# Attention scores for two heads at a time on 64-row tiles, with the second mask product 64 columns wide

### What is the reference?

```python
k = concatenate([k_img, k_word], axis=1); v = concatenate([v_img, v_word], axis=1)
scores = einsum('bhqd,bhkd->bhqk', q, k) / sqrt(8)
scores = where(kj <= qi + 1, scores, -10000.0) + mask
attn = softmax(scores, axis=-1)
out = einsum('bhqk,bhkd->bhqd', attn, v)
```

### What does the change do?

Each head's rows (3 for the maximum, 48 of data, 3 of mask) now fit in 64 partitions. Even heads of a group lie in rows 0 to 63 of qr and kr and odd heads in rows 64 to 127, so both tiles are half as large. A score product takes one 64-row half of the array, and the two heads of a pair follow each other on different halves and in different PSUM banks. A half holds only 64 rows of an identity, so a mask takes two products: one 128 columns wide, one 64 columns wide. Mask rows and zero rows are stored once with the data rows in DRAM, in place of separate loads for each group. In pass A the blocks t = 0 and t = 1 of all four heads share one piece and one DVE reduction; in pass B the key blocks 1 and 3 share a unit (11 units per group become 10).

```diff
-MASK_ROW = 64
-MAX_ROW = 96
+HALF = P // 2
+PAIRS = G // 2
+MAX_ROW = 0
+DATA_ROW = 3
+MASK_ROW = DATA_ROW + ROWS
-IMG = 32
+IMG = 64
...
+    out = [(0, [(j, 0)]) for j in range(G)]
+    out += [(1, [(j, 1), (j, 3)]) for j in range(G)]
+    out += [(2, [(2 * pair + i, 2) for pair in range(PAIRS)]) for i in range(2)]
...
-            qr = sb("qr", [P, SLOTS, G, S], BF16, at)
-            kr = sb("kr", [P, SLOTS, G, IMG + S], BF16, at)
+            qr = sb("qr", [P, SLOTS, PAIRS, S], BF16, at)
+            kr = sb("kr", [P, SLOTS, PAIRS, IMG + S], BF16, at)
...
-                for i in range(2):
-                    j = 2 * hp + i
-                    to = a_bank(("score", n, t, hp))[:, i, :]
-                    mm(to[:, 0:n_keys], qr[:, n % SLOTS, j, t * P:(t + 1) * P],
-                       kr[:, n % SLOTS, j, IMG:IMG + n_keys], start=True, stop=False)
-                    ins = mm(to[:, t * P:n_keys], identb[:, :], causal_a[:, :], start=False, stop=True)
+                to = a_bank(("score", n, t, pair))
+                for pr in range(PAIRS) if t < 2 else (pair,):
+                    at = n_keys * pr if t < 2 else 0
+                    for i in range(2):
+                        rows = slice(HALF * i, HALF * (i + 1))
+                        mm(to[:, i, at:at + n_keys], qr[rows, n % SLOTS, pr, t * P:(t + 1) * P],
+                           kr[rows, n % SLOTS, pr, IMG:IMG + n_keys], start=True, stop=False,
+                           tile_position=(HALF * i, 0), skip_group_check=True)
+                    for part in range(2):
+                        for i in range(2):
+                            rows = slice(HALF * i, HALF * (i + 1))
+                            turn, cut = part ^ i, HALF * part
+                            ins = mm(to[:, i, at + t * P + cut:at + n_keys], turned[rows, HALF * turn:HALF * turn + P],
+                                     causal_a[rows, turn, cut:], start=False, stop=(part == 1),
+                                     tile_position=(HALF * i, 0), skip_group_check=True)
...
+            def store_consts():
 
                 for m in range(3):
+                    sp.dma_start(k_rows_d[:, ROWS + m].rearrange("b h t -> b h t"),
+                                 mpart[:, m:m + 1, :].broadcast_to([B, H, IMG + S])).then_inc(masked, 16)
+                for b in range(B):
+                    sp.dma_start(q_rows_d[b, 0:DATA_ROW],
+                                 zero_row[:, :].rearrange("p (o t) -> p o t", o=1).broadcast_to([3, H, S])
+                                 ).then_inc(masked, 16)
...
             store_parts(0)
+            sp.wait_ge(mask_ready, 1)
+            store_consts()
             sp.wait_ge(filled, 2)
             sp.wait_ge(trimmed, 1)
-            sp.wait_ge(mask_ready, 1)
-            load_mask(0, 0, SLOTS, masked)
+            sp.wait_ge(masked, 16 * (3 + B))
             rows_stored(0)
             load_rows(0)
```

More of the change, by code:

```diff
@@ L90, with spans @@
 NU = len(UNITS)
+NC = 3
+def spans(k):
+    out, at = [], 0
+    for j, kc in UNITS[k - 1][1]:
+        out.append((j, kc, at))
+        at += S - kc * P
+    return out, at
 P_RING = 8
@@ L106, in sem @@
             return ctx.enter_context(nc.semaphore(name))
-        q_rows_d = [dram(f"q_rows{b}", (ROWS, H, S), BF16) for b in range(B)]
-        k_rows_d = [dram(f"k_rows{b}", (ROWS, H, IMG + S), BF16) for b in range(B)]
+        q_rows_d = dram("q_rows", (B, DATA_ROW + ROWS, H, S), BF16)
+        k_rows_d = dram("k_rows", (B, ROWS + 3, H, IMG + S), BF16)
         FREE1 = 1 + 2 * B * S
@@ L204, in build @@
             pimg = sb("pimg", [P, 2, S], F32, at)
-            mpart = sb("mpart", [B, 3, S], BF16, at)
+            mpart = sb("mpart", [B, 3, IMG + S], BF16, at)
             zero_row = sb("zero_row", [3, S], BF16, at)
@@ L215, in build @@
             nrm = sb("nrm", [P, B, 8], F32, at)
-            causal_a = sb("causal_a", [P, P], BF16, at)
-            causal_b = sb("causal_b", [P, P], BF16, at)
+            turned = sb("turned", [P, P + HALF], BF16, at)
+            causal_a = sb("causal_a", [P, 2, P], BF16, at)
+            causal_b = sb("causal_b", [P, 2, P], BF16, at)
+            kimg = sb("kimg", [P, B], F32, at)
+            parity = sb("parity", [P, 2], F32, at)
             hmask = sb("hmask", [P, H], F32, at)
@@ L336, in a_pieces, with chunk_units @@
         def a_pieces(n):
-            out = [("score", n, t, hp) for t in range(KC) for hp in range(G // 2)] if n < groups else []
+            out = [("score", n, t, pair) for t in range(KC) for pair in range(1 if t < 2 else PAIRS)
+                   ] if n < groups else []
             if 1 <= n <= groups:
-                out.insert(4 if n < groups else 0, ("maxT", n - 1))
+                out.insert(3 if n < groups else 0, ("maxT", n - 1))
             return out
-        def chunk_units(kc):
-            return [k + 1 for k, u in enumerate(UNITS) if u[0] == kc]
+        def chunk_units(c):
+            return [k + 1 for k, u in enumerate(UNITS) if u[0] == c]
         def b_pieces():
             out = [[] for _ in range(groups + 1)]
[L349 to L352, removed]
+            for at_chunk in range(groups * NC + 1):
+                n, c = divmod(at_chunk, NC)
+                if at_chunk < groups * NC:
+                    units = ([0] if c == 0 else []) + chunk_units(c)
                     out[n] += [("s", n, k) for k in units]
-                if c:
-                    out[n] += [("pv", *divmod(c - 1, KC))]
+                if at_chunk:
+                    out[n] += [("pv", *divmod(at_chunk - 1, NC))]
             out[groups - 1] += out.pop()
@@ L406, in chunk_of @@
             n, k = divmod(w, NU)
-            return n * KC + UNITS[k][0]
+            return n * NC + UNITS[k][0]
         def table(eng, row, first, n):
@@ L441, in build @@
         in_units = W3_AT
-        high_at = [8 + 6 * n for n in range(in_units)]
+        high_at = [6 + (11 * n) // 2 for n in range(in_units)]
         low_at = [v + 3 for v in high_at]
@@ L484, in store_parts @@
                     n = 2 * b + i
-                    rows = (k_rows_d if i else q_rows_d)[b].rearrange("(c d) h t -> (d h) c t", d=HD)
+                    rows = k_rows_d[b, 0:ROWS] if i else q_rows_d[b, DATA_ROW:DATA_ROW + ROWS]
+                    rows = rows.rearrange("(c d) h t -> (d h) c t", d=HD)
                     width = IMG + S if i else S
@@ L515, in load_rows @@
                     sp.wait_ge(s_done, s_index(n - SLOTS + 1, 0))
[L516 to L522, removed]
+                for i in range(2):
+                    heads = slice(g * G + i, (g + 1) * G, 2)
+                    q_to = slice(HALF * i, HALF * i + DATA_ROW + ROWS)
+                    k_to = slice(HALF * i + DATA_ROW, HALF * i + DATA_ROW + ROWS + 3)
+                    sp.dma_start(qr[q_to, n % SLOTS], q_rows_d[b, :, heads, :]).then_inc(qk_in[n % SLOTS], 16)
+                    sp.dma_start(kr[k_to, n % SLOTS], k_rows_d[b, :, heads, :]).then_inc(qk_in[n % SLOTS], 16)
             def store_max(n):
                 sp.wait_ge(a_used, a_at[("maxT", n)] + 1)
-                for m in range(3):
-                    sp.dma_start(qr[MAX_ROW + m:MAX_ROW + m + 1, n % SLOTS], mrow[m * G:(m + 1) * G, n % 2, :]
+                for i in range(2):
+                    to = HALF * i + MAX_ROW
+                    sp.dma_start(qr[to:to + 3, n % SLOTS], mrow[i:3 * G:2, n % 2, :]
                                  ).then_inc(max_in[n % SLOTS], 16)
             store_parts(0)
+            sp.wait_ge(mask_ready, 1)
+            store_consts()
             sp.wait_ge(filled, 2)
             sp.wait_ge(trimmed, 1)
-            sp.wait_ge(mask_ready, 1)
-            load_mask(0, 0, SLOTS, masked)
+            sp.wait_ge(masked, 16 * (3 + B))
             rows_stored(0)
@@ L607, in _ @@
             step(pool.memset(fill[:, :], 0.0))
-            step(pool.memset(fill[MASK_ROW:MASK_ROW + 3, 1:2], ONES2))
-            pool.memset(fill[MAX_ROW:MAX_ROW + 3, 2:3], ONES2).then_inc(fill_ready, 1)
+            for i in range(2):
+                pool.memset(fill[HALF * i + MAX_ROW:HALF * i + MAX_ROW + 3, 2:3], ONES2)
+                last = pool.memset(fill[HALF * i + 32:HALF * i + MASK_ROW + 3, 1:2], ONES2)
+            step(last)
+            for i in range(2):
+                last = pool.memset(fill[HALF * i + 32:HALF * i + MASK_ROW, 1:2], 0.0)
+            last.then_inc(fill_ready, 1)
             pool.wait_ge(fill_ready, 1)
@@ L613, in _ @@
                                pattern=[[-1, P]], channel_multiplier=1).then_inc(ident_ready, 1)
-            for t, v in ((identb, 0.0), (identh, 0.0), (causal_a, 0.0), (causal_b, 0.0), (tri, 1.0),
-                         (onesb, 1.0), (hmask, 1.0)):
+            for t, v in ((identb, 0.0), (identh, 0.0), (tri, 1.0), (onesb, 1.0), (hmask, 1.0)):
                 last = pool.memset(t[:, :], v)
+            pool.memset(turned[:, :], 0.0)
+            for t in (causal_a, causal_b):
```

(147 more changed lines are left out.)

10 lines of the change are left out of this document (3 added, 7 removed).

### What did one profiled run look like?

One profiled execution on the slowest core, in us unless ns is written; L12 is line 12 of the kernel. 1 busy time (PEld: TensorE's weight loads), 2 busy tenths in 40 slices (PEclk: granted clock), 3 DMA queues, 4 the chain that ended last, 5 costly groups with the idle time before them and its releaser, 6 DMA issues.

```text
span 379.8 us, 8168 instructions
## 1 busy us (share of the span) xinstructions
PE 289.4 (76%) x2765; PEld 194.1 (51%) x2765; DVE 262.9 (69%) x702; ACT 186.8 (49%) x413; POOL 124.9 (33%) x161
## 2 busy tenths in 40 slices
PE   2747669999998985579699999999916375599800
PEld 1346334444454543269698666666506343288700
DVE  4386867778887677779976777777675686278503
ACT  7333045678765773247645444445392216157502
POOL 8404000011101116771653322222220278037760
PEclk9975899999999998579999999999975669599975
DMA  5669990555331323542686111110002011412114
GB/s 162 260 186 268 310 378 19 148 156 160 102 112 59 114 65 98 163 167 80 212 232 190 42 31 30 30 29 16 23 26 99 14 49 43 104 44 61 43 39 166
DMA packets 23238, 43.07 MB, mean 113 GB/s; under 512 B 4173, under 2 KB 13612, under 8 KB 23070
## 3 DMA queue, kind: packets, MB, share of 16 engines
q0 software_dynamic: 8336, 26.47, 21.0%
q1 hardware_dynamic: 13758, 13.38, 13.4%
q10 hardware_dynamic: 1104, 2.70, 1.8%
HBM read 26.99 MB, written 15.30 MB: 111 GB/s over the span
## 4 chain that ended last, share of the span: by engine, by line
PE 50%; DVE 15%; POOL 11%; DMA 10%; issue 6%; ACT 5%; SPq 1%; ACTq 1%; POOLq 0%; DVEq 0%
PE pair L1164 10%; POOL y_rows L741 6%; PE bank L1013 5%; PE bank L1035 5%; PE pair L993 5%; DMA y_rows<-y_sb,id_lead 4%; POOL x_slots L687 4%; PE bank L1185 3%; PE pair L1134 3%; DVE mA L1485 2%; PE bank L1027 2%; PE bank L1174 2%; PE bank L1016 2%; PE pair L995 2%; DMA back<-y_rows 2%
## 5 line engine op out<-in xcount | busy, mean ns | idle before, releaser
L1485 DVE TENSOR_REDUCE mA<-pair 128x2 f32<-128x256 f32 (+3 forms) x64 | 50.9, 819 | 19.1 <-PE pair L995 18.9
L670 POOL DMA_DIRECT2D w_ring<-in_L_ffn_W_dram x24 | 18.4, 769 | 121.5 <-DVE w_sb L1425 102.7
L816 ACT ACTIVATE p_ring<-bank 128x512 f32<-128x512 f32 (+1 forms) x88 | 45.5, 578 | 21.2 <-PE bank L1016 21.2
L835 ACT ACTIVATE h<-pair,cols 128x128 f32<-128x128 f32 x108 | 30.7, 375 | 42.3 <-PE pair L1134 32.9
L687 POOL DMA_INDIRECT x_slots<-sent,slot x32 | 35.4, 1108 | 33.5 <-DVE slot L1739 19.2
L1164 PE MATMUL pair<-w_sb,h 128*128 x180 | 41.3, 379 | 0.0
L725 POOL DMA_INDIRECT y_rows<-y_sb,id_now x19 | 21.4, 1124 | 56.9 <-DVE y_sb L1633 40.2
L993 PE MATMUL pair<-kr,qr 128*128 128x128 bf16 (+3 forms) x128 | 33.4, 319 | 4.3 <-DVE mA L1485 3.3
L1013 PE MATMUL bank<-qr,kr 128*128 128x512 bf16 (+3 forms) x128 | 33.1, 302 | 0.5
L1425 DVE SCALAR_TENSOR_TENSOR w_sb<-w_ring,w_sb 128x1024 f16<-128x1024 f32 x24 | 29.2, 1216 | 0.2 <-ACT w_sb L789 0.2
L835 ACT ACTIVATE h<-bank,cols 128x128 f32<-128x128 f32 x76 | 21.7, 368 | 13.6 <-PE bank L1174 6.4
(11 more groups left out here) (300 smaller groups left out, 615.8 us busy)
## 6 DMA issues: line engine op xcount, KB each, us to landing
w_ring<-in_L_ffn_W_dram POOLq DMA_DIRECT2D x24, 512.0 KB, 5.0
x_slots<-w_sb POOLq DMA_DIRECT2D x2, 2064.0 KB, 20.1
fc_sb<-in_L_ffn_c_fc_dram POOLq DMA_DIRECT2D x4, 512.0 KB, 5.9
cp_sb<-in_L_ffn_c_proj_dram POOLq DMA_DIRECT2D x4, 512.0 KB, 7.1
back<-y_rows SPq DMA_DIRECT2D x8, 256.0 KB, 3.2
kr<-k_rows SPq DMA_DIRECT2D x8, 204.0 KB
qr<-q_rows SPq DMA_DIRECT2D x8, 192.0 KB
x_slots<-w_sb ACTq DMA_DIRECT2D x1, 1290.0 KB, 6.7
```

Source lines behind the costliest of these rows:

```text
L816: act.activation(p_ring[:, w % P_RING, 0:width], bank(4 + v % 3)[:, 0:width], ACT.Exp).then_inc(exp_done, 1)
L835: ins = act.activation(to[:, c * P:(c + 1) * P], got[:, c * P:(c + 1) * P], ACT.Gelu, bias=cols[:, bass.ds(e * HC + (bias_row + c), 1)], s ...
L1485: dve.tensor_reduce(mA[:, b, t, g * G + 2 * hp:g * G + 2 * hp + 2], got[:, :, 0:(t + 1) * P], AX_X, ALU.max).then_inc(a_used, 1)
```

### How fast was the old version?

| | before |
|---|---|
| time, median of 3 runs | 382.06 us |
| span of the profiled execution | 379.8 us |
| PE busy | 289.4 us, 76% |
| DVE busy | 262.9 us, 69% |
| ACT busy | 186.8 us, 49% |
| L993 and L1013, scores of pass A and pass B | 33.4 and 33.1 us busy |
| L995 and L1016, their mask products | 26.7 and 24.5 us busy |
| PE on the chain that ended last | 50% |

### What was predicted before the run?

PE was taken to bound steady attention at 11.56 us per group, then DVE and PE's waits at 10.0; 382 us less 12 in attention and 1 at the start gives 369 us, 361 to 378 in 8 cases of 10.

### What happened to the run time?

The kernel now needs 5.6% more time.

The changed kernel takes 404.47 us, the median of 4 runs (400.58 to 405.65), against 381.96 us before: a ratio of 1.056, with a 95% interval of 1.0507 to 1.0614.

The account below looks back on a forecast made before the run.

Parts of the forecast that it names:

- PE's work falls by 2 to 2.7 us per group of four heads: Steady attention: score and mask products run at once on two array halves, bringing PE to 9 to 9.5 us per group.
- a floor of 0.043 us per short product: Score and mask products in attention: if 0.043 us each bounds short ones, their sum is 4.1 us or a little more.
- DVE becomes the next limit, 10.0 us per group: Steady attention: DVE keeps about 8.6 us per group and PE waits for DVE and ACT, so 10.0 us per group.
- 1.6 us gained over seven and a half groups, 12 us: Attention: each group gains 1.6 us, 12 us in all; the first two groups, only pass A, gain little.
- The start gains 1 us net: Before attention: halved qr and kr fills could give 3 us; constants' DRAM trip and doubled loads leave 1 us net.
- ACT's two fills: At the start, ACT's fills of qr and kr, 3.17 and 3.59 us on the chain, both halve; could give 3 us.
- The stages behind attention only move forward: After attention: the later stages only start earlier; no gain or loss of their own was counted.
- The rival: the two halves of the array do not overlap, 389 us: Attention: without overlap PE works 0.9 us more per group, about 389 us; slower was given 0.07.

Follow-up runs that it names:

- the last kernel: The changed kernel with loads cut into 48 and 3 rows, constants spread and stored first, and GpSimd's bulk waiting for loads of groups 0 to 3: 369.9 us.

### Why was the prediction wrong?

The main cause of the measured outcome is that the change made each load of q and k rows 51 rows long instead of 48, and such loads kept only about 3 of 16 DMA engines busy: 72 GB/s at a DMA share of 0.20, where the 48-row loads of the kernel before moved 258 GB/s at 1.06 and GpSimd's bulk transfers (weights, and zeros to clear memory) 411 GB/s at 1.02. With each load cut into one of 48 and one of 3 rows, and nothing else altered, the changed kernel took 385.28 us instead of 404.47. With the loads of the kernel before cut into 34 and 14 rows it took 408.28 us (45 GB/s at a DMA share of 0.11 for the loads, about 2 engines of 16), and 382.97 us when they were cut into 32 and 16.

The prediction was 382 us less 12 us in attention less 1 us at the start, 369 us. Step by step:

- **PE's work falls by 2 to 2.7 us per group of four heads.** Right. PE was busy 9.97 us in 10 at 11.56 us per group, which is 11.5 us; with the loads mended it was busy 8.66 in 10 at 10.21, which is 8.8. Two 512-column scores with masks went from 0.56 to 0.39 us. I had feared a floor of 0.043 us per short product; six of them took 0.16 us, 0.027 each.
- **DVE becomes the next limit, 10.0 us per group.** Near for a steady group. DVE was busy 8.98 us in 10, and such a group took 10.21 us once loads were quick; I had DVE at 8.6 us per group, it was 9.2. As changed, a group took 10.8 us on average, since in every second one PE sat idle for 0.6 to 1 us until its row maxima landed, 4.8 to 5.1 us after they were sent. That the slow loads delayed them is not shown: with quick loads, beside the bulk, maxima took 4.84 and 5.07 us.
- **1.6 us gained over seven and a half groups, 12 us.** This term was mis-sized. From the first image scores to the first product behind attention took 110.0 us before the change, 104.7 with it, 103.1 with its loads cut into 48 and 3 rows, and 104.9 in the kernel of 369.9 us, told below: a gain of 5 to 7 us. The image scores of successive groups tell why. Before, they were 10.70 us apart at first, then four times 11.56, then 12.78 and 11.08; with the loads cut they were five times 10.2 us apart, then 11.45 and 11.23. I had taken the steady stretch for the whole.
- **The start gains 1 us net.** This is the step that failed, in the words "the constants' round trip through DRAM before the first loads, and twice as many loads, take most of it back". ACT's two fills became 3.4 us shorter (3.71 and 3.92 us, now 2.00 and 2.21), about as forecast. Against that the first loads started at 31.69 us instead of 25.30, pass A at 40.7 instead of 34.8, and image scores at 80.19 instead of 52.43: 27.8 us lost. I put the crawl of the loads at nothing without a reason, and never asked how a shape of 51 rows, or of 3 or 2 for the constants, would be spread.
- **What the 1 us left out.** Three losses stack. The loads crawl (mending them gave 19.2 us). The constants cost time too: cutting the loads and also spreading the constants over more engines and storing them first gave 382.14 us, 3 to 4 us more, while storing them first alone gave 402.28, which is 0.7 to 2.2 us less and about what the kernel before itself differed from one set of runs to the next (380.46 to 382.14). And the delay pushed the loads of groups 2 and 3 into GpSimd's bulk transfers, which wait only for groups 0 and 1. Before the change those loads were issued by 33.3 us, about when the bulk began; now from 45 to 73 us, in the midst of it. When the bulk waited for them too, on top of the other two repairs, the kernel took 369.9 us. The same wait with the 51-row loads and the constants left as they were gave 398.2 us, as the next group's loads then met the bulk (the last landed 19.90 us after its issue).
- **The stages behind attention only move forward.** They came 22.5 us later, from 162.4 to 184.9, and otherwise kept their length within 1 us.
- **The rival: the two halves of the array do not overlap, 389 us.** The time ended beyond that, but not by this way, as the halves overlapped (0.39 us in place of 0.56). The way that happened was not among those I weighed. That 369.9 us lies close to my 369 is chance. Of the 11.6 us by which that run's profile is shorter than the one before the change, 6.0 come from an earlier start of pass B, which needed a repair to the order of the bulk that I had not reckoned with, and only 5.1 from attention, where I had put 12.

### What carries over to other kernels?

When a change packs extra rows into a tile, look at the outermost size of every DMA that follows from it, not only at its bytes: 51 rows cost 19 us here that 48 and 3 did not. In the profile the sign was a low DMA share with compute engines idle (0.20), a rate that is a small multiple of one engine's (72 GB/s against 24), and issues on SyncE's queue as long as their transfers (1.3 to 1.8 us). And when several queues share the DMA engines, a delay of a few microseconds can cost many, if it moves small urgent transfers from before a bulk one to behind it: here the first loads started 6.4 us later and the first image scores 27.8, and in the last kernel holding the bulk back gave 12.2 us.

### What did the runs show that I had not expected?

- Issuing a load of q or k rows took SyncE 0.25 to 0.5 us when nothing queued, 1.3 to 1.8 us when 51-row loads queued up, and up to 7.46 us when bulk traffic ran as well. As the row maxima are issued by the same engine, they waited for all of it.
- Six products of 64 rows, two 128-column scores and four masks of 128 and 64 columns, take 0.16 us together.
- The row maxima, 12 KB for one group, took 4.67 us to land where the loads ahead of them had been quick (the cut into 32 and 16 rows), 13.28 to 14.07 us when the loads of groups 2 and 3 had been issued into the bulk, and 22.40 us behind 34-row loads and the bulk.
